# Normalizing the attention probabilities on VectorE instead of GpSimd

## The diff under test

The product of the probabilities with the reciprocal sums is issued by VectorE right behind the reciprocal, with the same operands, and no longer by GpSimd. On TensorE the transpose of o moves behind the last projection of the period. On VectorE the statistics of the next input move behind the low part of hc and the clipping of the exponentials. Four waits are added on VectorE for its own older instructions.

```diff
--- before.py
+++ after.py
@@ -529,10 +529,10 @@
                     project(i + 2, 1, 1)
                 if exists(i + 1):
                     transpose_prob(i + 1, 0)
-                if exists(i - 1):
-                    transpose_o(i - 1)
                 if exists(i + 2):
                     project(i + 2, 1, 2)
+                if exists(i - 1):
+                    transpose_o(i - 1)
                 if follows(i + 3):
                     transpose_h(i + 3)
                 if exists(i + 1):
@@ -773,6 +773,12 @@
                 dve.wait_ge(exp_set, count(2, p, b + 1))
                 dve.reciprocal(pinv[:, b, :], psum_row[:, b, :]).then_inc(pinv_set, 1)
 
+            def normalize_prob(p, b):
+                dve.wait_ge(pinv_set, count(2, p, b + 1))
+                dve.tensor_tensor(prob[:, b, :, :], prob[:, b, :, :],
+                                  pinv[:, b, :].rearrange("p (h m) -> p h m", m=1).to_broadcast([P, H, N]),
+                                  ALU.mult).then_inc(prob_set, 1)
+
             def clip_exp(p, b):
 
                 dve.wait_ge(e1_set, count(2, p, b + 1))
@@ -781,6 +787,8 @@
             def elu(p, b):
 
                 dve.wait_ge(e1m_set, count(2, p, b + 1))
+                if later(p, 1):
+                    dve.wait_ge(hc_lo_set, count(2, p - 1, b + 1))
                 dve.tensor_tensor(y1[:, b, :], at_v, e1[:, b, :], ALU.max).then_inc(y1_set, 1)
 
             def hc_lo_part(p, b):
@@ -793,6 +801,8 @@
 
             def scale_gamma(p):
                 dve.wait_ge(mv2_set, count(1, p, 1))
+                if later(p, 1):
+                    dve.wait_ge(out_set, count(1, p - 1, 1))
                 for b in range(2):
                     last = dve.scalar_tensor_tensor(yg[:, b, :], y2[:, b, :], mv2[:, b, 0:1], gamma_b[:, :],
                                                     ALU.subtract, ALU.mult)
@@ -829,6 +839,8 @@
 
             def invert_sums2(p):
                 dve.wait_ge(exp2_set, count(1, p, 1))
+                if later(p, 1):
+                    dve.wait_ge(o2_set, count(1, p - 1, 1))
                 dve.reciprocal(pinv2[:, :], psum_row2[:, :]).then_inc(pinv2_set, 1)
 
             def elu2(p):
@@ -862,6 +874,8 @@
             def add_residual(p):
                 dve.wait_ge(ff2_done, count(1, p, 1))
                 dve.wait_ge(o2b_set, count(1, p, 1))
+                if later(p, 1):
+                    dve.wait_ge(yg_set, count(1, p - 1, 1))
                 dve.tensor_tensor(y2[:, :, :].rearrange("p b o -> p (b o)"), ffn,
                                   o2b[:, :, :].rearrange("p b o -> p (b o)"), ALU.add).then_inc(y2_set, 1)
 
@@ -945,6 +959,7 @@
                     hc_lo_part(i - 2, 1)
                 if exists(i - 1):
                     invert_sums(i - 1, 1)
+                    normalize_prob(i - 1, 1)
                 if follows(i + 1):
                     h_lo(i + 1)
                 if exists(i - 1):
@@ -977,13 +992,13 @@
                     add_up(i - 3)
                 if exists(i):
                     negate_shift(i, 0)
+                if exists(i - 2):
+                    invert_sums2(i - 2)
+                if exists(i - 1):
+                    hc_lo_part(i - 1, 0)
+                    clip_exp(i - 1, 1)
                 if follows(i + 3):
                     statistics1(i + 3)
-                if exists(i - 2):
-                    invert_sums2(i - 2)
-                if exists(i - 1):
-                    hc_lo_part(i - 1, 0)
-                    clip_exp(i - 1, 1)
                 if exists(i):
                     mask_f2_ready(i, 1)
                     mask_f2(i, 1)
@@ -991,6 +1006,7 @@
                     normalize1(i + 2)
                 if exists(i):
                     invert_sums(i, 0)
+                    normalize_prob(i, 0)
 
             periods(period)
 
@@ -1003,12 +1019,6 @@
                 pool.tensor_tensor(veps[:, :], mv[:, :, 1], eps_row[:, :], ALU.add).then_inc(veps_set, 1)
                 pool.wait_ge(veps_set, count(1, p, 1))
                 pool.tensor_tensor(r[:, :], veps[:, :], neg_half[:, :], ALU.pow).then_inc(rstd_set, 1)
-
-            def normalize_prob(p, b):
-                pool.wait_ge(pinv_set, count(2, p, b + 1))
-                pool.tensor_tensor(prob[:, b, :, :], prob[:, b, :, :],
-                                  pinv[:, b, :].rearrange("p (h m) -> p h m", m=1).to_broadcast([P, H, N]),
-                                  ALU.mult).then_inc(prob_set, 1)
 
             def add_b2(p):
                 pool.wait_ge(o2_set, count(1, p, 1))
@@ -1060,12 +1070,8 @@
                     add_beta(i - 4)
                 if follows(i + 1):
                     reciprocal_root(mv1, veps1, rstd1, mv1_set, veps1_set, rstd1_set, i + 1)
-                if exists(i - 2):
-                    normalize_prob(i - 2, 1)
                 if exists(i - 4):
                     reciprocal_root(mv2, veps2, rstd2, mv2_set, veps2_set, rstd2_set, i - 4)
-                if exists(i - 1):
-                    normalize_prob(i - 1, 0)
                 if exists(i - 3):
                     add_b2(i - 3)
                 if i == -1:
```

More of the change, by code:

```diff
@@ L531, in period @@
                     transpose_prob(i + 1, 0)
+                if exists(i + 2):
+                    project(i + 2, 1, 2)
                 if exists(i - 1):
                     transpose_o(i - 1)
-                if exists(i + 2):
-                    project(i + 2, 1, 2)
                 if follows(i + 3):
@@ L979, in period @@
                     negate_shift(i, 0)
-                if follows(i + 3):
-                    statistics1(i + 3)
                 if exists(i - 2):
@@ L986, in period @@
                     clip_exp(i - 1, 1)
+                if follows(i + 3):
+                    statistics1(i + 3)
                 if exists(i):
```

## The program it belongs to

```python
h = jnp.maximum(_layernorm(x, axis=-1), 0.0)          # x: [64, 128, 256]
# _gat_heads, four heads, then once more with one head
Wh = jnp.einsum('bnf,hfo->bhno', h, W)
f1 = jnp.einsum('bhno,ho->bhn', Wh, a[:, :O])
f2 = jnp.einsum('bhno,ho->bhn', Wh, a[:, O:])
e = f1[:, :, :, None] + f2[:, :, None, :]
e = jnp.where(e > 0, e, 0.01 * e)
e = jnp.where(adj[None, None] > 0, e, NEG_INF)
attn = softmax(e, axis=-1)
o = elu(jnp.einsum('bhnm,bhmo->bhno', attn, Wh))
...
y = relu(out @ w1 + b1) @ w2 + b2 + out
return x + layernorm(y) * ln_gamma + ln_beta
```

## Baseline

| what | value |
|---|---|
| time, median of 3 | 756.88 us |
| profiled execution: its time, its span | 756.36 us, 754.4 us |
| TensorE matmul busy | 720.9 us (96%) |
| VectorE busy | 568.4 us (75%) |
| ScalarE busy | 581.9 us (77%) |
| GpSimd busy | 221.5 us (29%) |
| of that, the 64 products of the probabilities | 70.2 us |
| share of TensorE in the chain that ended last | 93% |
| mean granted TensorE clock | 0.978 |

### Profiler output for the unedited kernel

One profiled execution on the slowest core, in us unless ns is written; L12 is line 12 of the kernel. 1 busy time (PEld: TensorE's weight loads), 2 busy tenths in 40 slices (PEclk: granted clock), 3 DMA queues, 4 the chain that ended last, 5 costly groups with the idle time before them and its releaser, 6 DMA issues.

```text
span 754.4 us, 16629 instructions
## 1 busy us (share of the span) xinstructions
PE 720.9 (96%) x5532; PEld 704.7 (93%) x5532; DVE 568.4 (75%) x1797; ACT 581.9 (77%) x1670; POOL 221.5 (29%) x270
## 2 busy tenths in 40 slices
PE   8599999999999999999999999999999999999863
PEld 5599999999999999999999999999999999999853
DVE  5757877778787777787877778787777787877753
ACT  3288888888878787887888888878787887888731
POOL 4322223233221333333123233221333333122211
PEclk9699999999999999999999999999999999999985
DMA  6010110111110011111110111110011110100110
GB/s 220 15 42 17 35 37 16 44 43 43 43 44 29 26 32 44 43 43 43 36 36 17 43 43 44 44 43 29 27 32 43 43 43 29 30 29 2 35 47 18
DMA packets 29831, 29.59 MB, mean 39 GB/s; under 512 B 1969, under 2 KB 29617, under 8 KB 29745
## 3 DMA queue, kind: packets, MB, share of 16 engines
q1 hardware_dynamic: 29746, 28.52, 12.4%
HBM read 20.13 MB, written 8.39 MB: 38 GB/s over the span
## 4 chain that ended last, share of the span: by engine, by line
PE 93%; DVE 4%; ACT 1%; issue 1%; DMA 0%; POOLq 0%; DVEq 0%; SPq 0%; ACTq 0%; POOL 0%
PE at_ps L409 14%; PE mix_ps L332 8%; PE mix_ps L337 8%; PE mix_ps L333 8%; PE wh_ps L332 8%; PE wh_ps L333 8%; PE wh_ps L337 8%; PE ffn_ps L332 4%; PE ffn_ps L333 4%; PE ffn_ps L337 4%; PE ffn_ps L443 4%; PE sc_ps L380 4%; PE sc_ps L398 4%; PE wh_ps L347 2%; PE ffn_ps L452 2%
## 5 line engine op out<-in xcount | busy, mean ns | idle before, releaser
L1009 POOL TENSOR_TENSOR prob<-prob,pinv 128x512 f32<-128x512 f32 x64 | 70.2, 1097 | 258.4 <-DVE pinv L774 258.4
L332 PE MATMUL wh_ps<-wh_hi,hT_hi 128*128 128x344 f32 x384 | 131.1, 344 | 2.6 <-DVE wh L753 2.0
L332 PE MATMUL mix_ps<-wo_hi,hc_hi 128*128 128x258 f32 x512 | 131.4, 294 | 0.0
L333 PE MATMUL mix_ps<-wo_lo,hc_hi 128*128 128x258 f32 x512 | 125.2, 282 | 0.0
L409 PE MATMUL at_ps<-probT,wh 128*128 128x128 f32 x1024 | 125.0, 275 | 0.2 <-ACT probT L607 0.2
L333 PE MATMUL wh_ps<-wh_lo,hT_hi 128*128 128x344 f32 x384 | 122.9, 322 | 0.0
L409 PEld LDWEIGHTS at_ps<-probT,wh 128*128 128x128 f32 x1024 | 119.4, 192 | 0.5 <-ACT probT L607 0.5
L583 ACT ACTIVATE prob<-score,nshift 128x128 f32<-128x128 f32 x256 | 99.7, 397 | 0.0
L332 PEld LDWEIGHTS mix_ps<-wo_hi,hc_hi 128*128 128x128 f32 x512 | 96.9, 189 | 0.8
L333 PEld LDWEIGHTS mix_ps<-wo_lo,hc_hi 128*128 128x128 f32 x512 | 96.7, 189 | 0.9
L337 PE MATMUL wh_ps<-wh_hi,hT_lo 128*128 128x344 f32 x384 | 92.3, 321 | 0.0
(11 more groups left out here) (98 smaller groups left out, 1746.6 us busy)
## 6 DMA issues: line engine op xcount, KB each, us to landing
x_sb<-in_x SPq DMA_DIRECT2D x32, 256.0 KB, 2.7
xr<-in_x SPq DMA_DIRECT2D x32, 256.0 KB, 2.9
out<-out_sb SPq DMA_DIRECT2D x32, 256.0 KB, 2.2
wh_raw<-in_L_gnn_W_heads SPq DMA_DIRECT2D x2, 512.0 KB, 4.8
wo_raw<-in_L_gnn_W_out SPq DMA_DIRECT2D x1, 1024.0 KB, 7.5
w_raw<-in_L_gnn_w SPq DMA_DIRECT2D x2, 256.0 KB, 6.6
a_out_b<-in_L_gnn_a_out SPq DMA_DIRECT2D x1, 256.0 KB, 7.8
b_b<-in_L_gnn_b SPq DMA_DIRECT2D x1, 128.0 KB, 5.9
```

Of the source, the lines that this page charges most:

```text
L332: pe.matmul(dst, w_hi[c], m_hi[c], start=(c == 0), stop=False)
L333: pe.matmul(dst, w_hi[c], m_lo[c], start=False, stop=False)
L1009: pool.tensor_tensor(prob[:, b, :, :], prob[:, b, :, :], pinv[:, b, :].rearrange("p (h m) -> p h m", m=1).to_broadcast([P, H, N]), ALU.mul ...
```

## Timing with the edit

Change in run time: +0.21%.

The changed kernel takes 758.63 us (median of 15 executions, 756.92 to 759.14) beside 756.42 us (15 executions, 755.98 to 757.15) for the kernel before on the same chip: a ratio of 1.0021 with a 95% interval of 1.0013 to 1.0029. That is 1.0 to 2.2 us longer, 1.6 us at the ratio itself.

The account below looks back on a forecast made before the run. The prediction took TensorE to bound the kernel where the change acts. A steady-state sum of 0 and +0.3 us in the last periods gave 757.2 us, 8 times in 10 between 754.8 and 759.8 us.

Parts of the forecast that it names:

- the earlier block: Steady state: the block of normalized probabilities of half 0, ready at 398.40 us and taken at 399.82, gets ready slightly earlier, gaining nothing.
- VectorE's two products a period: Steady periods: two added VectorE instructions, 0.8 us each, 1.6 us a period, fit into its 2.5 and 1.0 us waits for ScalarE.
- The strongest way to a slower end: Every period: 0.8 us reaches oT_lo undiminished, overrunning its 0.59 us margin by 0.2 us, 32 times, giving about 763.5 us.
- The steady state's sum: Steady periods: the gain from the earlier block and the cost of VectorE's added work and later transpose come to 0.
- three products of VectorE: Last two or three periods, without projections: 0.8 us each in VectorE's chain, between -1 and +2.4 us, taken as +0.3 us.
- the credit for GpSimd's products of 1.1 us: Last two or three periods: three GpSimd products of 1.1 us each were assumed replaced in VectorE's chain by its own.

## Looking back

### Why the prediction was nearly right, and what it missed

The prediction was 757.2 us within 754.8 to 759.8 us, most likely a difference within 0.2%. Measured were 758.63 us and a ratio of 1.0021 (1.0013 to 1.0029): inside the range, but slower by a little more than 0.2%. That it lies inside owes to the width of the range, 5 us: of the loss's two terms one was taken at nothing and the other at less than half. **The main cause of the loss that the traces show is one product of 64 in the drain of the pipeline, 0.7 us; a further 0.5 us came with the changed orders of the two engines; the other 63 moved products cost nothing that shows.** In what follows the steady part reaches from the first attention product to the last spread of f2 (in the last period with projections), the drain's first stretch from there to the last attention product, and the rest of the span from there to the end.

- *TensorE is full in the middle, so the earlier block is worth nothing there.* Right. TensorE was busy for 100.00 of 100 us at 300 to 400 us before and after.
- *VectorE's two products a period, 0.8 us each, vanish in its idle time ahead of oT_lo (the low part of the transposed o, which the feed-forward needs) and of ff_lo (the low part of the feed-forward's activations).* Right. A product took 0.69 us, the idle time ahead of oT_lo fell from 81.2 to 61.8 us in sum, and oT_lo ended 0.60 us ahead of its matmul (0.59 us before). With 63 products on VectorE and everything else in the old order, the steady part took 651.0 us beside 651.1 us, and the drain's first stretch 19.7 us in both.
- *The strongest way to a slower end, 0.2 us of overrun at oT_lo in each of 32 periods.* It didn't happen: that margin didn't move.
- *The steady state's sum is 0.* Off by 0.5 us. With the moved transpose and the moved statistics alone, the products left on GpSimd, the steady part took 651.6 us instead of 651.1 us. TensorE waits for nothing there in the trace and keeps its busy share of 100%, but its matmuls follow each other a little more slowly: a full period takes 21.77 us instead of 21.75 us. I had taken a changed order without a new wait as free. Some 8 of the 20 ns lie where the moved transpose stands; which of the two moves brings the other 12, and by what, is open.
- *In the drain three products of VectorE may stand in its chain in place of three of GpSimd's, between -1 and +2.4 us; I took +0.3 us.* The place was right, the size too small: it is +0.7 us. With the product of the last pair's half 0 alone moved to VectorE, the first stretch took 20.4 us instead of 19.7 us, and with that one put back on GpSimd in the changed kernel it took 19.7 us again. The step that was off is the credit for GpSimd's products of 1.1 us: they were not in the chain, so nothing came off it, and one of VectorE's, not three, came on in full. GpSimd's 1.13 us ran beside VectorE's clipping of e and its o, while VectorE's 0.69 us stand ahead of them; with the wait on the reciprocal, e came 0.75 us and y 0.78 us later. ScalarE then waited 0.74 us and TensorE 0.56 us for y. TensorE did take the block of probabilities without a wait in that stretch, but its next attention product could start only behind y, and did so 0.69 us later than before.

The two terms make 1.2 us of the 1.6 us that the ratio gives; the second measurement of the changed kernel gave a mean 1.44 us up. What is left, 0.2 to 0.4 us, isn't settled. It may lie in where TensorE's clock falls at the end, and this may carry a part of the whole: 14 of 27 executions of the changed kernel took 758.43 us or more and the other 13 at most 757.50 us, while none of 73 of the kernel before took more than 757.57 us, and no trace of the longer group was kept. In the eight traces that were, the rest of the span behind the last attention product took from 40.1 to 42.9 us for nearly the same work, and it goes with the clock. It was 40.1 and 40.2 us where the clock was full until 734.5 us, 41.1 to 41.3 us where it had fallen by 733 us, 41.4 and 41.6 us where it was 0.50 from 722.6 to 725.6 us and full again until 736 us, and 42.9 us where it was 0.50 in both places. The windows of the shortest, the changed kernel with one product back on GpSimd (busy time of each engine, then granted clock, DMA):

```profile
core 0: us, PE busy (x) PEld busy (x) DVE busy (x) ACT busy (x) POOL busy (x), PEclk, DMA share, GB/s
...
720.00:730.00 10.00, 6.61 (x53) 5.99 (x51) 3.72 (x9) 4.27 (x10) 1.76 (x2) 1.00 0.01 2
730.00:740.00 10.00, 3.61 (x14) 2.55 (x15) 5.21 (x15) 2.68 (x8) 3.43 (x4) 0.73 0.16 52
740.00:756.00 16.00, 4.88 (x22) 4.32 (x20) 4.17 (x10) 1.44 (x4) 0.95 (x2) 0.50 0.05 16
```

The windows of the longest, the kernel with the changed orders and the products on GpSimd, with the same columns:

```profile
720.00:730.00 10.00, 7.16 (x45) 6.99 (x46) 3.02 (x7) 3.40 (x8) 1.39 (x2) 0.83 0.00 0
730.00:740.00 10.00, 4.64 (x17) 2.74 (x15) 4.89 (x14) 2.71 (x10) 2.08 (x3) 0.63 0.19 55
740.00:756.00 16.00, 5.80 (x24) 5.27 (x24) 4.87 (x11) 2.02 (x5) 2.31 (x4) 0.61 0.05 16
```

The first kept the full 2.4 GHz through 720 to 730 us; the second had a mean of 0.83 there, so a part at 1.2 GHz, and got fewer matmuls done in it (45 beside 53). From 715 to 722 us TensorE had been busy for 4.52 of 7 us in the first and for 4.44 us in the second, and in both its longest wait for VectorE in the drain was 2.5 us; yet the clock fell there in one execution and held in the other. The Trainium skill, "TensorE: Matmul & The Clock Gate", section "What's actually happening", says that the window of activity by which this clock is set runs freely and doesn't start anew with the kernel. The traces fit it, in that nearly equal work had its fall, and in the filling its rise, at different places, but no run here shows the window itself.

### What to carry to other kernels

Work moved onto an engine with idle time is free only where idle time of that engine stands between the moved work and the next step that the bottleneck waits for. In the steady state of a software pipeline that can be read off one period, but filling and draining have other limits and have to be read by themselves: here 63 of 64 products vanished in idle time and one, in the drain, cost 0.7 us. When the bottleneck's big jobs run out, the order of the engine that is then last matters, and a product placed "right behind its input" stands ahead of what is more urgent. An offload engine with a slower instruction can be the better place there (1.13 us on GpSimd, 0.69 us on VectorE), because it runs beside the chain and not in it. And a new order on the engine that is always busy needs a measured period, even where it adds no wait: here the new orders of the two engines cost 20 ns in each.

### What the runs showed of the hardware

In the kernel before, a product on GpSimd held up VectorE's clipping of e a few times: twice that of the 128x1024 e of the first layer (at 687.75 and 706.26 us) and three times that of the 128x512 e of the second (at 70.77, 658.11 and 679.86 us). Here are the last of the first kind and the first of the second, each with the product that held it up:

```profile
705.81 1.04 POOL L1009 TENSOR_TENSOR prob<-prob,pinv 128x512 f32<-128x512 f32 x1 [2.19 <-DVE pinv L774]
706.26 1.13 DVE L779 TENSOR_SCALAR e<-e 128x1024 f32<-128x1024 f32 x1 [0.54 <-ACT e L619]
...
70.58 1.04 POOL L1009 TENSOR_TENSOR prob<-prob,pinv 128x512 f32<-128x512 f32 x1 [10.50 <-DVE pinv L774]
70.77 1.13 DVE L837 TENSOR_SCALAR e<-e 128x512 f32<-128x512 f32 x1 [0.27 <-ACT e L631]
```

The first of these steps in the changed kernel:

```profile
706.48 0.69 DVE L778 TENSOR_TENSOR prob<-prob,pinv 128x512 f32<-128x512 f32 x1
707.09 0.69 DVE L785 TENSOR_SCALAR e<-e 128x1024 f32<-128x1024 f32 x1
```

The clipping of the 128x1024 e took 1.13 us when it began under GpSimd's product, which ended at 706.85 us, and 0.69 us without one. So this product, of the last pair's half 1, cost less on VectorE than it took: the reciprocal ahead of it started 0.71 us later than before (706.27 and 705.56 us), but e ended only 0.39 us later (707.78 and 707.39 us), because the 0.54 us of idle time and 0.44 us of hindrance are gone. The Trainium skill, "SBUF — State Buffer", section "Who interferes with whom", says that VectorE, in the modes in which it uses two ports for one tensor (which a `tensor_scalar` can enter), contends with GpSimd for a shared pair of ports, and that the first to issue has the pair for its whole instruction while the other is blocked. The trace fits a block and not a slower pace. The 128x1024 e ended 0.55 us behind the end of GpSimd's product both times. The 128x512 e, which took 0.43 us at the median, ended 0.28 us behind it all three times, though the product had 0.85, 0.59 and 0.57 us to go when e began. Both are some 0.14 us less than the instruction takes otherwise. In line with that, in 28 periods the 128x1024 e began 0.09 to 0.10 us ahead of the product's end and took no longer than its 0.69 us.
